# Expert tiles: the transposes of the gated rows moved between the gate and the up product

**Profiler page.** How to read it: one execution, slowest core, us unless ns; L and a number is a source line. 1 busy time by engine, 2 the same in 40 slices (tenths; PEclk the granted TensorE clock), 3 DMA queues, 4 the chain that set the end, 5 groups by cost and what they waited for, 6 DMA issues and landing times.

```text
span 455.0 us, 5672 instructions
## 1 busy us (share of the span) xinstructions
PE 388.9 (85%) x1791; PEld 286.3 (63%) x1792; DVE 190.9 (42%) x624; ACT 140.7 (31%) x285; POOL 168.4 (37%) x186
## 2 busy tenths in 40 slices
PE   2797999999999999999971779999999998059665
PEld 2454556766667675677761358888888887038664
DVE  4862434132431313211447724343343343495764
ACT  4202311321123111223310235444444444057512
POOL 3710129220611105102311746666666653360720
PEclk9755755575555555556955599999999999666668
DMA  8600002110230000200000011111111120600002
GB/s 226 222 1 1 0 0 84 56 46 0 76 89 0 1 0 0 69 1 0 24 23 1 1 40 42 41 46 40 40 46 40 40 42 29 190 3 0 0 25 69
DMA packets 20932, 18.85 MB, mean 41 GB/s; under 512 B 2179, under 2 KB 17283, under 8 KB 20912
## 3 DMA queue, kind: packets, MB, share of 16 engines
q1 hardware_dynamic: 18416, 13.48, 10.0%
q0 software_dynamic: 2496, 5.12, 4.2%
HBM read 13.94 MB, written 4.65 MB: 41 GB/s over the span
## 4 chain that ended last, share of the span: by engine, by line
PE 78%; DVE 7%; issue 5%; DMA 4%; POOL 3%; ACT 2%; SPq 1%; DVEq 0%; ACTq 0%; POOLq 0%
PE ps_acc L1270 12%; PE ps_T L1481 8%; PE ps_A L1230 7%; PE ps_B L1257 6%; PE ps_acc L1490 5%; PE ps_B L1258 5%; PE ps_A L1231 5%; PE ps_B L1256 5%; PE ps_A L1170 3%; PE ps_A L1171 3%; PE ps_A L1172 3%; PE ps_B L1170 2%; PE ps_B L1172 2%; PE ps_B L1171 2%; PE ps_T L1547 2%
## 5 line engine op out<-in xcount | busy, mean ns | idle before, releaser
L1270 PEld LDWEIGHTS ps_acc<-sb_vblk,sb_probs 124*128 124x128 f32 (+1 forms) x320 | 63.8, 291 | 1.3 <-issue 0.6
L801 DVE TENSOR_REDUCE sb_negmax<-ps_A 128x4 f32<-128x308 f32 x64 | 31.0, 500 | 78.8 <-PE ps_A L1231 78.5
L567 ACT ACTIVATE sb_probs<-ps_B 124x512 f32<-124x512 f32 (+1 forms) x40 | 23.9, 597 | 129.9 <-PE ps_B L1258 129.9
L1270 PE MATMUL ps_acc<-sb_vblk,sb_probs 124*128 124x27 f32 (+1 forms) x320 | 61.2, 345 | 0.0
L1058 DVE TENSOR_TENSOR sb_work<-sb_work,ps_B 128x512 f32<-128x512 f32 x39 | 26.8, 687 | 72.2 <-PE ps_B L1172 54.7
L471 POOL DMA_INDIRECT expert_rows<-sb_work,sb_didx x39 | 38.4, 984 | 38.0 <-DVE sb_work L1065 38.0
L464 POOL DMA_INDIRECT sb_work<-normed_rows,sb_gidx x39 | 38.1, 976 | 15.7 <-issue 11.3
L385 POOL TENSOR_SCALAR sb_rstd<-sb_mv 128x4 f32<-128x4 f32 x15 | 3.6, 239 | 104.7 <-DVE sb_mv L733 104.3
L1481 PE MATMUL ps_T<-sb_down_w,sb_TF 128*128 x312 | 41.4, 276 | 0.6 <-DVE sb_work L1065 0.6
L1481 PEld LDWEIGHTS ps_T<-sb_down_w,sb_TF 128*128 128x128 f32 x312 | 37.9, 191 | 4.5 <-issue 1.0
L1230 PE MATMUL ps_A<-sb_kq_hi,sb_QA 64*128 64x308 f32 x64 | 37.4, 584 | 1.9 <-DVE sb_negmax L801 1.6
(11 more groups left out here) (261 smaller groups left out, 666.9 us busy)
## 6 DMA issues: line engine op xcount, KB each, us to landing
sb_work<-in_w_gate SPq DMA_DIRECT2D x8, 256.0 KB, 5.9
sb_work<-in_w_up SPq DMA_DIRECT2D x8, 256.0 KB, 2.9
sb_down_w<-in_w_down SPq DMA_DIRECT2D x8, 256.0 KB, 3.6
sb_work<-expert_rows SPq DMA_DIRECT2D x8, 256.0 KB, 4.8
sb_X<-in_x SPq DMA_DIRECT2D x4, 256.0 KB, 6.1
normed_rows<-sb_XN SPq DMA_DIRECT2D x4, 256.0 KB, 2.5
out<-sb_X SPq DMA_DIRECT2D x4, 256.0 KB, 2.3
sb_work<-normed_rows,sb_gidx POOLq DMA_INDIRECT x39, 2.5
```

What stands on the lines that cost most here:

```text
L801: dve.tensor_reduce(negmax[:, t, h0:h0 + GH], ringA[job % 2][:, 0:GH * SK].rearrange("p (h k) -> p h k", k=SK), AX_X, ALU.max, negate=True ...
L1270: ins = pe.matmul(accs[t // 2][:, a:a + 3 * OC], probs[0:m, n % 3, t * P:(t + 1) * P], vblk[0:m, b, c, :], start=(c == 0 and t % 2 == 0), ...
```

**Timings so far.**

| what | value |
|---|---|
| median of 3 runs | 455.69 us |
| lowest and highest run | 454.98 and 456.08 us |
| the profiled execution, span | 455.0 us |
| PE busy | 388.9 us (85%), 1791 matmuls |
| DVE busy | 190.9 us (42%) |
| ACT busy | 140.7 us (31%) |
| POOL busy | 168.4 us (37%) |
| PE busy, 300 to 320 us (expert stage) | 19.61 of 20.00 us, granted clock 1.00 |
| PE busy, 320 to 340 us (expert stage) | 19.25 of 20.00 us, granted clock 1.00 |

**Reference program.**

```python
x = x + _L0_xattn_ref(_layernorm(x), ctx_1024, ctx_1024, ...)
x = x + _L0_ffn_ref(_layernorm(x), router_w, w_gate, w_up, w_down)   # the part that is touched
x = x + _L1_xattn_ref(_layernorm(x), ctx_1024, ...)
x = x + _L1_ffn_ref(_layernorm(x), ...)

def _L0_ffn_ref(x, router_w, w_gate, w_up, w_down):   # 2048 rows of 128, 8 experts, 2 of them per row, FF = 512
    scores = softmax(xf @ router_w.T)
    topk_scores, topk_ids = top_k(scores, 2)          # normalized to sum 1, spread to cw[row, expert]
    for each expert e:
        h = silu(xf @ w_gate[e]) * (xf @ w_up[e])
        acc = acc + cw[:, e][:, None] * (h @ w_down[e])
```

**Patch.** On TensorE a step was: transposes of the tile before, gate and up product, token transpose of the next tile, down product of the tile two back. Now it is: gate product, transposes of the tile before, up product, and the rest as it was. On ScalarE the SiLU of a tile goes ahead of the copy of the transposes of the tile before. VectorE and GpSimd are not touched.

```diff
@@ ScalarE
             def step(i, k):
+                if k < ST:
+                    silu(i, k)
                 if 1 <= k <= ST:
                     ht_copy(i, k - 1)
-                if k < ST:
-                    silu(i, k)
                 if k + 1 < ST:
                     xt_high(i, k + 1)
@@ TensorE
-            def gate_up(i, k, e):
+            def half_up(i, k, e, n):
 
                 s, u = 4 * i + k, k % 2
                 pe.wait_ge(xt_ready, s + 1)
                 high, low = XT_hi[:, u * P:(u + 1) * P], XT_lo[:, u * P:(u + 1) * P]
-                for o, n, done in ((ringA[u], 0, gate_filled), (ringB[u], 2, up_filled)):
-                    right = [gate_up_w[:, bass.ds(e * (4 * FF) + (n + part) * FF, FF)] for part in range(2)]
-                    three(o[:, :], (high, low), right).then_inc(done, 1)
+                right = [gate_up_w[:, bass.ds(e * (4 * FF) + (2 * n + part) * FF, FF)] for part in range(2)]
+                three((ringA, ringB)[n][u][:, :], (high, low), right).then_inc((gate_filled, up_filled)[n], 1)
 
...
             def step(i, k, e):
 
+                if k < ST:
+                    half_up(i, k, e[k], 0)
                 if 1 <= k <= ST:
                     turn_hidden(i, k - 1)
                 if k < ST:
-                    gate_up(i, k, e[k])
+                    half_up(i, k, e[k], 1)
                 if k + 1 < ST:
                     turn_tokens(i, k + 1)
                 if k >= 2:
                     down(i, k - 2, e[k - 2])
```

**Predicted.** The prediction took TensorE to bound the expert stage. Of 38 steps, the 30 without a joint would each wait about 0.20 us for the low part, 6 us more, giving 461.7 us, range 457.0 to 466.0 us.

**After the run.** Slower: a run takes 1.6% more time than it did.

The changed kernel takes 462.59 us (median of 4 runs, 459.77 to 464.27), the kernel before, run beside it, 455.88 us (454.98 to 458.55): a ratio of 1.0161, 95% interval 1.0086 to 1.0237, or about 7 us slower. The profiled executions have spans of 461.6 and 455.0 us.

The account below looks back on a forecast made before the run.

Parts of the forecast that it names:

- Slower by a wait of TensorE for the low part: Expert stage: the gate, now first in TensorE's step, waits for VectorE's low part; 6 us in all, chance of slower 0.81.
- VectorE ends the low part 1.38 us after the last up pass begins: VectorE's queue: the low part, made behind the product, ends 1.38 us after the last up pass began; gate wants 1.24.
- A wait of 0.20 us a step: Expert stage: TensorE waits about 0.20 us for the low part in each of 30 steps without a joint, 6 us.
- the 0.06 us between the product and the transposes: Head of the old step: transposes follow the product by 0.06 us; the forecast also allowed 0.06 us for the semaphore.
- the shift: Head of TensorE's step: with the transposes' 0.40 us gone, the gate wants to begin 1.24 us after the last up pass.
- TensorE back to back before, but for 0.37 us at each joint: Expert stage before: tile steps of 2.89 us without idle time, except 0.37 us of issue at each of eight joints.
- the forecast's strongest counter-case: Expert stage: the product paces the step, the low part comes in time, eight 0.37 us gaps close: 452.7 us; faster 0.09.
- The gap at a joint of the loop covers the wait: Loop turns, entry and exit: in 8 of 38 steps the joint's 0.37 us gap covers the 0.20 us wait.
- The total: Expert stage: 30 steps without a joint pay 0.20 us each, 6 us, for a forecast of 461.7 us.
- ScalarE's part, SiLU ahead of the copy: ScalarE: it has room for SiLU first, since gate ends earlier than up; no time was put on it.

Follow-up runs that it names:

- variants: Four edits of the changed kernel: low part first (ratio to before 1.0098), gate without low part (0.9992), token transpose ahead of up (1.0282), both earlier (0.9905).
- both edits: Changed kernel with the token transpose ahead of up and the low part ahead of the product on VectorE: 449.05 and 450.11 us, ratio 0.9905.

**Why the forecast came out right, and where its sum was off.**

The main cause: in the new order the gate product stands first in TensorE's step and needs the low part of the next tokens, which VectorE makes behind the product of SiLU and up. The transposes moved behind the gate push up, and so the product and the low part, 0.46 us later within the step (the last up pass begins 1.71 us after the first gate pass, before 1.25), while the gate now wants the low part where the transposes used to stand. With the gate freed of the low part, its passes and their order kept, the step fell from 3.24 to 2.85 us, and the kernel from 1.6% slower to no difference from before (0.9992, 0.9955 to 1.0029).

- Slower by a wait of TensorE for the low part: right. The forecast was 461.7 us within 457 to 466; measured were 462.59 us against 455.88 us. Moving the low part ahead of the product on VectorE brought 5.7 of 8.4 us of the stage back, and with the token transpose moved ahead of up as well, TensorE no longer waited for the low part and the step fell to 2.84 us.
- VectorE ends the low part 1.38 us after the last up pass begins: right for the steps of 3.24 us, where it ended 1.38 us after it (322.57 to 323.95).
- A wait of 0.20 us a step: too small, the mis-sized term of the sum. Against TensorE's own pace of 2.84 us the changed step of 3.24 us holds 0.40 us, and two of the four steps of a loop turn, at 3.32 us, hold 0.48. The pieces: a step of 3.09 us was forecast; 0.09 us more come from the start behind the semaphore, 0.15 us after the low part's end (323.95 to 324.10), where the forecast took the 0.06 us between the product and the transposes; 0.06 us more because the shift was 0.46 us and not 0.40. The 3.32 us steps in the loop, where VectorE starts the product later (0.59 us after the last up pass instead of 0.49, 329.05 to 329.64), were not in the sum.
- TensorE back to back before, but for 0.37 us at each joint (a turn of the loop): not quite. The transposes took 0.49 us there, but 0.44 us in the changed kernel and its variants, where they stand behind gate; this reads as 0.05 us of waiting for the product in each 2.90 us step, though no run of the old order without that wait was made. Two of the four steps of a loop turn took 3.00 us and held more, and a joint cost 0.53 us over a plain step (3.43 - 2.90). The premise of the forecast's strongest counter-case, that the product paces the step, was true; its conclusion fell because the low part came late.
- The gap at a joint of the loop covers the wait: right, and it did more than the forecast had. The forecast left such a step as long as it was; it went from 3.43 to 3.25 us, 0.01 us over a plain changed step, so gap and wait overlap nearly whole.
- The total: the stage lost 8.4 us (115.53 to 123.89) and not 6. The 30 steps without a joint lost 9.4 us together, 0.31 us each and not 0.20, and the 8 with one gained 1.0 us. The rest of the profiled execution was 1.8 us shorter (6.6 us between the spans). So the forecast's nearness to the measured time is partly luck. Why the rest was shorter is open: the stage began 1.3 us later, and from the last gate pass to the end it took 72.1 instead of 75.1 us. The trace of the kernel before stands apart there, as the changed kernel and its four variants all took 71.2 to 72.1 us; beside the variants the kernel before had spans of 451.6 to 452.5 us where the traced one is 455.0. Whether its end always takes 75.1 us isn't shown, as there is one trace of it.
- ScalarE's part, SiLU ahead of the copy: as forecast, not on the path. The product waited for up in the changed trace (68.4 us over 33 waits from 270 to 380 us) and only once for SiLU. That half of the change wasn't run alone.

**What to carry to other kernels.**

When a piece of work moves from the head of a step to its middle, look at what then stands at the head: its input needs to be ready earlier by as much as the moved piece was long, and everything behind the moved piece comes later by the same. Follow that input through the queue of the engine that makes it: here it was ready to be made 0.27 us earlier and stood behind an operation that waited for TensorE. The order on the helper engine has to change together with the order on TensorE; with the low part first and the tokens turned ahead of up, the same change was 1% faster than before instead of 1.6% slower.

**What the runs showed that was not expected.**

- A wait doesn't cost the same everywhere. TensorE started 0.06 us after VectorE's product had ended when a transpose waited, and 0.15 us after the low part when the gate did. What makes the difference wasn't tried.
- The joint of the loop grows when TensorE has nothing else to wait for: 0.81 us over a plain step with both edits (3.65 - 2.84), 0.53 us before (3.43 - 2.90), 0.01 us in the changed kernel (3.25 - 3.24), where the wait for the low part overlaps it.
- From 20 to 30 us after the last down product began, TensorE's granted clock was 0.82 and then 0.52 in the trace of the kernel before, the second nearly all at the 1.2 GHz level, but 0.98 and 1.00, the 2.4 GHz level, in that of the changed one, and 0.91 to 1.00 in those of its four variants. TensorE had been busy for 1.15 us of the first 10 us in both, and for 4.12 us (before) and 3.29 us (changed) of the next 10, at a granted clock of 0.50. Whether that made the end of the kernel shorter stays open.
